# A four-layer transformer with mixtures of experts: who copies the chosen experts' weights, and when owners and biases are read

## The edit

VectorE copies blocks 1 to 3 of every dynamic group, ScalarE still block 0, GpSimd none. The owners are read into registers by loads of four at a time, VectorE's right after it has computed them, and its three copies of the first dynamic group come ahead of the first combine copies. TensorE transposes the combine matrix for the next group in the middle of a group's down matmuls, not after them. The bias rows are transposed and written out in attention 0, not at the start of M0. The weights of attention 3 are loaded ahead of those of M2.

```diff
@@ sync engine @@
+                    if n == 2:
+                        load_attn(3)
                     if n < 3:
                         for p in range(2 if n else 0, 4):
                             load_w1(n, p)
...
-                        load_attn(3)
...
-                    sp.wait_ge(w1c_pool, done)
-                    sp.wait_ge(w1c_dve, 2 * done)
+                    sp.wait_ge(w1c_dve, 3 * done)
@@ gpsimd @@
-            pool.memset(rw1[CR:P, :, 768:2 * 768], 0.0).then_inc(pad_ready, 1)
...
+                if n == 0:
+                    pool.wait_ge(q_rel_pool, TT)
+                    for e in range(E):
+                        pool.memset(rw1[CR:P, e, 768:2 * 768], 0.0).then_inc(pad_ready, 1)
+                        pool.wait_ge(pad_ready, e + 1)
...
-                ids = [pool.value_load(owner[0:1, 4 + g:5 + g], min_val=0, max_val=E - 1) for g in range(4)]
...
-                w1_copy(0)
...
-                w2_copy(0)
-                for d in range(1, 4):
-                    w1_copy(d)
-                    w2_copy(d)
@@ scalar @@
+                if n == 0:
+                    act.wait_ge(b1T_ready, 2)
+                    act.dma_start(b1_rows[:, 0:E * CHUNKS].rearrange("i r n -> r i n"), b1T[0:E * CHUNKS]).then_inc(b1_out, 16)
+                    act.dma_start(b1_rows[2, E * CHUNKS:], b1T[E * CHUNKS:, 2]).then_inc(b1_out, 16)
...
+                if m == 0:
+                    act.wait_ge(b1_out, 32)
+                    act.wait_ge(pad_ready, E)
+                    act.dma_start(rw1[CR:CR + 1, :, 768:2 * 768], b1_row(0, 0, E)).then_inc(b1_row_in, 16)
...
-                ids = [act.value_load(owner[0:1, g:g + 1], min_val=0, max_val=E - 1) for g in range(4)]
+                _, ids = nc.values_load_multi_w_load_instructions(owner[0:1, 0:4], engines=[mybir.EngineType.Activation], min_val=0,
+                                                                  max_val=E - 1)
@@ tensor @@
+                        if kind != "shared" and c == (0 if glu else HB) and r + 1 < ROUTED[m]:
+
+                            turn_combine(r + 1)
...
                 for r in range(ROUTED[m]):
-                    if r:
-                        turn_combine(r)
-                        if r + 1 < ROUTED[m]:
-                            up(sh + r + 1)
+                    if r and r + 1 < ROUTED[m]:
+                        up(sh + r + 1)
@@ vector @@
+                    dve.wait_ge(owner_ready, OPEN[m] + 1)
+                    _, ids1 = nc.values_load_multi_w_load_instructions(owner[0:1, 4:8], engines=[mybir.EngineType.DVE], min_val=0, max_val=E - 1)
+                    _, ids2 = nc.values_load_multi_w_load_instructions(owner[0:1, 8:12], engines=[mybir.EngineType.DVE], min_val=0, max_val=E - 1)
+                    _, ids3 = nc.values_load_multi_w_load_instructions(owner[0:1, 12:16], engines=[mybir.EngineType.DVE], min_val=0, max_val=E - 1)
+                    ids = (*ids1, *ids2, *ids3)
                     if glu:
                         glu_hidden(sh)
+                    w1_copy(0, 0)
+                    w1_copy(0, 1)
+                    w1_copy(0, 2)
                     combine_turned(0)
-                    ids = [dve.value_load(owner[0:1, 8 + g:9 + g], min_val=0, max_val=E - 1) for g in range(8)]
-                    w1_copy(0, 0)
...
                         if d < 4:
                             w1_copy(d, 0)
+                            w1_copy(d, 1)
                         turned(r)
                         if glu and r + 1 < ROUTED[m]:
                             glu_hidden(sh + r + 1)
                         if d < 4:
-                            w1_copy(d, 1)
-                        group_out(r)
+                            w1_copy(d, 2)
                         if r + 1 < ROUTED[m]:
                             combine_turned(r + 1)
+                        group_out(r)
                         if 1 <= d - 1 < 4:
                             w2_copy(d - 1, 0)
                             w2_copy(d - 1, 1)
+                            w2_copy(d - 1, 2)
```

More of the change, by code:

```diff
@@ L209, in metaformer_kernel @@
         B_S, B_PT, B_O, B_PROJ = ((6, 7), (0, 1)), (2, 3), (4, 5, 4), (6, 7)
-        B_LN, B_WARM, B_B1T = (7, 6), 0, 1
+        B_LN, B_WARM, B_B1T = (7, 6), 0, 5
         B_HP, B_HT, B_TAIL, B_SUM, B_GT = ((0, 1), (2, 3)), (5, 6), 7, 4, 3
@@ L260, in metaformer_kernel @@
         xd2_psum, xd2_act, xd2_dve = sem("dynamic_tokens_psum"), sem("dynamic_tokens_act"), sem("dynamic_tokens_dve")
-        w1c_act, w1c_pool, w1c_dve = sem("block_w1_copied_act"), sem("block_w1_copied_pool"), sem("block_w1_copied_dve")
-        w2c_act, w2c_pool, w2c_dve = sem("block_w2_copied_act"), sem("block_w2_copied_pool"), sem("block_w2_copied_dve")
+        w1c_act, w1c_dve = sem("block_w1_copied_act"), sem("block_w1_copied_dve")
+        w2c_act, w2c_dve = sem("block_w2_copied_act"), sem("block_w2_copied_dve")
         hp_psum, hp_ready = sem("hidden_psum"), sem("hidden_ready")
@@ L454, in _ @@
                     sp.wait_ge(w1c_act, done)
-                    sp.wait_ge(w1c_pool, done)
-                    sp.wait_ge(w1c_dve, 2 * done)
+                    sp.wait_ge(w1c_dve, 3 * done)
                     if n == 0:
-                        sp.wait_ge(b1_out, 16)
+                        sp.wait_ge(b1_out, 32)
                         load_b1_rows(1)
@@ L462, in _ @@
                     sp.wait_ge(w2c_act, done)
-                    sp.wait_ge(w2c_pool, done)
-                    sp.wait_ge(w2c_dve, 2 * done)
+                    sp.wait_ge(w2c_dve, 3 * done)
                 elif n == 2:
@@ L477, in _ @@
                     sp.wait_ge(w1c_act, DYN0[4])
-                    sp.wait_ge(w1c_pool, DYN0[4])
-                    sp.wait_ge(w1c_dve, 2 * DYN0[4])
+                    sp.wait_ge(w1c_dve, 3 * DYN0[4])
                     for p in range(4):
@@ L482, in _ @@
                     sp.wait_ge(w2c_act, DYN0[4])
-                    sp.wait_ge(w2c_pool, DYN0[4])
-                    sp.wait_ge(w2c_dve, 2 * DYN0[4])
+                    sp.wait_ge(w2c_dve, 3 * DYN0[4])
                     for p in range(4):
@@ L508, in _ @@
             pool.memset(gates[:, :, E:E + 1], 1.0).then_inc(pool_ready, 1)
-            pool.wait_ge(pool_ready, 5)
-            pool.memset(rw1[CR:P, :, 768:2 * 768], 0.0).then_inc(pad_ready, 1)
-            pool.wait_ge(pad_ready, 1)
             pool.memset(lnm[:, :], 0.0).then_inc(thirds_ready, 1)
@@ L569, in moe @@
                     return
-                pool.wait_ge(owner_ready, OPEN[m] + 1)
-                ids = [pool.value_load(owner[0:1, 4 + g:5 + g], min_val=0, max_val=E - 1) for g in range(4)]
[L572 to L589, removed]
-                w1_copy(0)
                 pool.wait_ge(part2_ready, OPEN[m] + 1)
@@ L731, in moe @@
                     act.activation(expl[:, t, :], logits[:, t, :], ACT.Exp, bias=nmax_l[:, t:t + 1]).then_inc(expl_ready, 1)
[L733 to L736, removed]
                 def hidden(g):
@@ L814, in _ @@
             for k, (kind, n) in enumerate(BLOCKS):
-                if k == 1:
-                    b1_turned()
                 x_transposed(k, LN_WEIGHT.get((kind, n)))
@@ L829, in x_transposed @@
                 moe_next = BLOCKS[k][0] == "moe"
[L830 to L835, removed]
                 stay_warm(13 if BLOCKS[k] == ("attn", 3) else 5)
@@ L1026, in scales @@
                     pe.wait_ge(rwide_ready, 4 * (GROUPS * n + g + 1))
+                    if n == 0 and g == 0:
+                        pe.wait_ge(b1T_ready, 2)
                     if g:
@@ L1034, in attn @@
                 pe.wait_ge(kT_dve, kT_copies(n, False))
+                if n == 0:
+                    pe.wait_ge(b1_in, 48)
+                    for i in range(3):
+                        rows = MOE[(0, 1, 3)[i]]["n"] * CHUNKS
+                        ins = pe.transpose(bank[B_B1T][0:rows, i * P:(i + 1) * P], b1[:, i, 0:rows], ident)
+                    ins.then_inc(b1T_psum, 1)
                 stay_warm(3, B_PT[0])
@@ L1149, in up @@
                         pe.wait_ge(w1c_act, d + 1)
-                        pe.wait_ge(w1c_pool, d + 1)
-                        pe.wait_ge(w1c_dve, 2 * (d + 1))
+                        pe.wait_ge(w1c_dve, 3 * (d + 1))
                     for b in range(2):
@@ L1196, in down @@
                         pe.wait_ge(w2c_act, d + 1)
-                        pe.wait_ge(w2c_pool, d + 1)
-                        pe.wait_ge(w2c_dve, 2 * (d + 1))
+                        pe.wait_ge(w2c_dve, 3 * (d + 1))
                     for c in range(chunks):
@@ L1470, in attn @@
                 row_max(1)
+                if n == 0:
+                    dve.wait_ge(b1T_psum, 1)
+                    dve.tensor_copy(b1T[0:E * CHUNKS, 0:2].rearrange("p i n -> p (i n)"), bank[B_B1T][0:E * CHUNKS, 0:2 * P]).then_inc(b1T_ready, 1)
+                    dve.tensor_copy(b1T[:, 2], bank[B_B1T][0:9 * CHUNKS, 2 * P:3 * P]).then_inc(b1T_ready, 1)
```

(14 more changed lines are left out.)

## The computation

```python
BLOCKS = (("attn", 0), ("moe", 0), ("attn", 1), ("moe", 1), ("attn", 2), ("attn", 3), ("moe", 2), ("moe", 3), ("moe", 4))
# one mixture: 8 experts, each token goes to its best two
logits = einsum('btc,ce->bte', x, Wg); gates, top_idx = top_2(softmax(logits))
h = act(einsum('btc,ech->bteh', x, W1) + b1)      # 192 -> 768
y = einsum('bteh,ehc->btec', h, W2) + b2          # 768 -> 192
out = einsum('bte,btec->btc', gates, y)
```

## Baseline

| | |
|---|---|
| median of three runs | 498.44 us |
| profiled execution, its own time | 503.69 us |
| its span | 501.8 us |
| mean granted TensorE clock | 0.937 |
| PE busy | 427.8 us (85%) |
| DVE busy | 256.7 us (51%) |
| ACT busy | 177.1 us (35%) |
| POOL busy | 110.1 us (22%) |
| POOL copies into sw1 (L581) | 16 of 1918 ns |
| DVE copies into sw1 (L1621) | 32 of 1033 ns |
| chain that ended last | PE 61%, issue 11%, DVE 7%, DMA 6% |
| on that chain: bias rows to DRAM (b_rows<-b1T) | 9.29 us from 49.51 |
| on that chain: weights of attention 3 (wproj) | 9.29 us from 270.86 |

### Profiler output for the unedited kernel

How to read it: one execution, slowest core, us unless ns; L and a number is a source line. 1 busy time by engine, 2 the same in 40 slices (tenths; PEclk the granted TensorE clock), 3 DMA queues, 4 the chain that set the end, 5 groups by cost and what they waited for, 6 DMA issues and landing times.

```text
span 501.8 us, 9675 instructions
## 1 busy us (share of the span) xinstructions
PE 427.8 (85%) x3763; PEld 283.0 (56%) x3763; DVE 256.7 (51%) x661; ACT 177.1 (35%) x428; POOL 110.1 (22%) x145
## 2 busy tenths in 40 slices
PE   6799796778899989778999979999996977986976
PEld 5677643446576744346677757566653544653434
DVE  4675606643565537544475485422524645454452
ACT  1286122432167242332294293221442522322421
POOL 7601251320001251221001111200250222141220
PEclk9799978979999998889999999999998979998787
DMA  5299800007189300034299102189420007910000
GB/s 152 53 283 339 241 2 1 2 1 191 66 210 379 107 1 1 1 91 101 93 219 379 32 0 87 19 275 344 129 72 2 1 1 196 304 67 0 1 1 17
DMA packets 22683, 56.01 MB, mean 112 GB/s; under 512 B 4219, under 2 KB 7254, under 8 KB 22639
## 3 DMA queue, kind: packets, MB, share of 16 engines
q1 hardware_dynamic: 22452, 55.29, 37.2%
q10 hardware_dynamic: 187, 0.11, 0.1%
HBM read 53.21 MB, written 2.18 MB: 110 GB/s over the span
## 4 chain that ended last, share of the span: by engine, by line
PE 61%; issue 11%; DVE 7%; DMA 6%; SPq 5%; ACT 5%; DVEq 4%; POOL 2%; ACTq 0%; POOLq 0%
PE bank L1172 20%; PE bank L1213 10%; PE bank L1183 4%; PE bank L1245 4%; DVEq L1665 3%; ACT sw L682 3%; DMA wproj<-in_A_wproj_dram 3%; PE bank L1001 2%; PE bank L851 2%; PE bank L974 2%; DMA b_rows<-b1T 2%; PE bank L888 2%; PE bank L1238 2%; PE bank L1017 2%; PE bank L883 1%
## 5 line engine op out<-in xcount | busy, mean ns | idle before, releaser
L1172 PE MATMUL bank<-sw,qT 65*32 65x384 f32 (+1 forms) x512 | 56.3, 589 | 26.4 <-issue 18.1
L759 ACT ACTIVATE hT<-bank 128x384 f32<-128x384 f32 x34 | 16.5, 491 | 138.2 <-PE bank L1183 137.7
L1621 DVE COPY sw<-rw 128x1536 f32 x32 | 33.1, 1033 | 47.6 <-PE bank L1172 27.4
L851 PE MATMUL bank<-warm 128*128 128x256 f32 x204 | 51.7, 395 | 1.2 <-DVE warm L1710 1.2
L1172 PEld LDWEIGHTS bank<-sw,qT 65*32 65x32 f32 (+1 forms) x512 | 19.4, 125 | 52.9 <-issue 52.9
L682 ACT ACTIVATE sw<-bank,nmax 128x256 f32<-128x256 f32 (+1 forms) x96 | 43.7, 493 | 11.0 <-DVE nmax L1447 6.7
L581 POOL COPY sw<-rw 128x1536 f32 x16 | 30.7, 1918 | 70.3 <-PE bank L1172 56.1
L851 PEld LDWEIGHTS bank<-warm 128*128 128x128 f32 x204 | 38.1, 197 | 5.5 <-DVE warm L1710 1.2
L1172 PE MATMUL bank<-rw,qT 128*32 128x384 f32 (+3 forms) x320 | 36.2, 531 | 4.5 <-issue 3.6
L1213 PE MATMUL bank<-rw,hT 128*32 128x192 f32 (+1 forms) x432 | 27.8, 365 | 12.7 <-DVE hT L1634 10.6
L589 POOL COPY sw<-rw 128x1152 f32 (+1 forms) x16 | 16.8, 1049 | 94.4 <-PE bank L1213 94.4
(11 more groups left out here) (188 smaller groups left out, 740.4 us busy)
## 6 DMA issues: line engine op xcount, KB each, us to landing
rw<-in_M_w_dram SPq DMA_DIRECT2D x16, 1152.0 KB, 16.3
rw<-in_M_w_dram SPq DMA_DIRECT2D x16, 768.0 KB, 8.2
rw<-in_M_w_dram SPq DMA_DIRECT2D x20, 384.0 KB, 9.5
rw<-in_M_w_dram SPq DMA_DIRECT2D x8, 576.0 KB, 11.4
wqkv<-in_A_wqkv_dram SPq DMA_DIRECT2D x4, 432.0 KB, 6.4
rel_scratch<-sw SPq DMA_DIRECT2D x4, 372.0 KB, 2.3
wproj<-in_A_wproj_dram SPq DMA_DIRECT2D x4, 288.0 KB, 7.4
sw<-rel_scratch SPq DMA_DIRECT2D x10, 96.0 KB
```

The source lines that it names most:

```text
L759: act.activation(hT[:, b * 384:(b + 1) * 384], bank[B_HT[b]][:, 0:384], ACT.Copy).then_inc(hT_act, 1)
L851: pe.matmul(bank[b][:, 0:T], warm[:, 0:P], warm[:, :], start=True, stop=True)
L1172: ins = pe.matmul(to, tokens, weights, start=(c == 0), stop=(c == KC - 1))
L1621: dve.tensor_copy(sw1[:, 2 + i], rw1[:, bass.ds(ids[4 * i + d], 1), :].rearrange("p a n -> p (a n)")).then_inc(w1c_dve, 1)
```

## Forecast, written ahead of the run

TensorE was taken to bound the mixtures, except while waiting for copied weights. The terms summed to 37 us, less 4 us for VectorE falling behind: 498.4 - 33 = 465 us, range 453 to 480.

## Timing with the edit

The kernel now needs 11.5% less time.

The changed kernel takes 441.86 us (median of ten runs, 439.04 to 445.12); the kernel before, run beside it, 501.21 us (496.08 to 509.69). By these medians it is 59 us less, where 33 us were forecast. Some executions of a kernel take a few per cent longer at a lower clock, and the ratio of 0.885 (95% interval 0.8805 to 0.890) leaves them out: without four such executions the median of before is 499.3 us, so that the change gives about 57 us.

A forecast was written before the change was run, and what follows sets the result against it.

The forecast's parts named there:

- Why GpSimd came late: Dynamic groups: GpSimd's sw1 copy stands behind its sw2 copy of the group before, so up starts 3.01 us late.
- waits called issue: Before the up matmuls (L1172): 21.7 us of TensorE waits labelled issue, all taken to be waits for GpSimd's copies.
- The lower clock behind the gaps: Matmuls after TensorE's waits run slower: 5 us to recover behind GpSimd's gaps, 3 us behind VectorE's register-load waits.
- VectorE as the new limit: Dynamic groups: VectorE's 7.2 us per group exceeds TensorE's 6.6, so a gap of 3 gives back about 2.3 us.
- VectorE falling behind: Whole kernel: 4 us taken off the summed 37 us gain because VectorE might not keep up.
- Owner loads: Four mixtures: three loads of four while VectorE is idle recover 8 of 14.5 us of waits, plus 3 of clock.
- Combine transposes: Mixtures: issuing the combine transposes earlier gives 2 us.
- Bias rows: Start of M0: moving the bias rows away gives 2 us, since the first up there waited for them.
- The weights of attention 3: Attention 3: loading its weights earlier gives under 1 us, as warm-up matmuls cover their landing.
- The strongest way to the other side: First groups and every down: VectorE's longer queue holds TensorE 2 to 3 us, cancelling the gain, at about 500 us.

## Looking back

### Why the direction was right and the size was wrong

**The outcome and its main cause.** The kernel went from 501.2 to 441.9 us. In each of four mixtures TensorE had stood waiting three times: twice for expert weights that GpSimd copied, 22.5 us in all, and once for VectorE behind its single register loads, 14.5 us in all. Behind most of these waits it ran at a lower clock. The change removed both: between the profiled executions idle time fell by 36.3 us and the busy time of the same 3763 matmuls by 26.0 us. Put back alone, GpSimd's copies of block 1 made it 488.1 us. With the same copies put back and TensorE kept busy through the gaps by warm-up matmuls of the gap's length it was 464.2 us: 22.3 us is the waiting, 23.9 us the clock behind it, each uncertain by a few us. So the main cause of the gain is that the gaps are gone, and about half of what a gap cost lay in the slow matmuls behind it.

**Why GpSimd came late: right.** The prediction put it down to the sw1 copy for a group standing behind the sw2 copy of the group before in GpSimd's queue. With GpSimd doing only the sw1 copy the time was 441.3 us, that of the change, though this copy still took 2.27 us. One reading was off: of the 21.7 us of waits called issue, all of which were laid to GpSimd, 3.6 us stood ahead of static groups, which read no copied weights. The sum counted only the six gaps of 3.0 us and the two in M4. With the rest of the change in, taking the sw2 copy alone off GpSimd would have been enough.

**The lower clock behind the gaps: the step that failed most.** It was given 5 us behind the gaps and 3 us behind VectorE's waits, 8 in all. The profile already had the evidence: clock 0.87 to 0.94 in the four mixtures, and behind five of eight gaps up matmuls of 4.05 to 4.55 us against 2.79 us. Even the one pair of rows that was read, an up matmul group of 4.05 us behind a gap against 2.79 us, makes 1.26 us a gap and 10 us for eight. And more ran slow than the up: the transposes behind two of the gaps (1.54 instead of 0.88 us), and the down matmuls behind a wait for VectorE (24 in 1.90 instead of 1.18 us). Measured in place of the 8 us: 23.8 us of busy time in the four mixtures, and 2.5 in attention 0. With the GpSimd copies put back a group took 13.5 us, 3.4 of them gap; with the gap filled 10.2; without the gap 6.7. On the clock the Trainium skill, "TensorE: Matmul & The Clock Gate", section "Why this matters for your kernels", says to leave no long idle gaps between bursts of matmuls, since the clock then returns to its lower level. The trace agrees, with a granted clock of 0.54, nearly all of it the lower level, in the 7.5 us after an idle stretch of 3.4 us. In the kernel before, whose gaps were 2.2 to 3.0 us, it went either way: three of eight ups behind a gap took 2.79 us, two of them behind gaps of 3.0 us, while one behind a gap of 2.2 us took 4.55. With GpSimd's copies put back, and gaps of 2.6 to 3.4 us, all eight were slow.

**VectorE as the new limit: wrong in three of the four mixtures.** It was given 7.2 us of work per group against 6.6 of TensorE's, so a gap of 3 us was to give back 2.3, and another 4 us were taken off for VectorE falling behind, which charges the same shortfall twice. The gaps gave back their 22.5 us whole, where 14 and 3 were counted. In M1 VectorE was busy for 5.92 us of a 6.67 us group, and TensorE had no idle time in it. The three sw2 copies had been priced like sw1 copies, 2.9 us; they took 2.09 us, 0.70 each. The trace of before had both prices: two such copies took 1.43 us for the first dynamic group of M1, 0.72 each, and 3.16 us for the second, beside GpSimd's copies. With GpSimd back on its copies two of VectorE's took 3.55 us. Taking GpSimd away made these copies cheaper. In M4 the prediction was right in kind: there TensorE waits 0.6 to 0.8 us for VectorE's sw1 copies in three groups, 2.2 us in all.

**Owner loads: right in kind, too small.** Eight single loads had cost 4.9 us of VectorE's time; 8 us of waits and 3 us of clock were expected back. Three loads of four take 3.07 us in a stretch in which TensorE has work, and the 14.5 us of waits have given way to 1.4 us for the combine copies there. With twelve loads one at a time, after the first combine copies, the kernel took 475.4 us: the loads took 7.33 us and TensorE waited 7.5. Against the changed kernel this is 33.5 us more, and GpSimd's copies put back cost 46.2. The two do not add up to the gain of 59, since each is the loss with all else changed. How the 59 us divide between the two stays open.

**Attention 0: left out.** Nothing was forecast there, and 6.5 us came. GpSimd had been clearing part of rw1 for 5.21 us, and a small VectorE operation that met it took 4.94 us instead of 0.26. The change moved that memset behind the relative positions and cut it in eight. With the memset back at the start in one piece the operation took 5.05 us, attention 0 6.8 us more, and the kernel 445.6 us, 3.8 us more.

**The small terms.** Combine transposes: 2 us expected, 1.5 us by the medians with the old order put back (443.4 us), within the spread. Bias rows: 2 us expected; the first up matmuls of M0 start 11.6 us after the layer norm instead of 12.5, so 0.9 us. TensorE still waits 2.3 us there for something that the profile does not name; that it is the bias row, whose transfer is issued at 46.40 under the weight loads, is likely and not shown. The weights of attention 3: under 1 us expected, and no gain is seen; attentions 2 and 3 together took 74.8 us instead of 73.8.

**The strongest way to the other side** was that VectorE's longer queue would hold TensorE at every down. What was left of it was 3.5 us of waits for sw2 in four places and the 2.2 us in M4.

### What to carry to other kernels

Count a gap on TensorE with what it does to the matmuls behind it: here a 3.4 us gap cost 6.8 us, and filling it with warm-up matmuls of its own length gave back half; filled with twice as many, it gave back nothing (490.9 us against 488.1 with the gaps empty). When one engine prepares operands for two stages, look at the order in its queue first: a copy whose input is free early should not stand behind one that waits for a later event. Price a copy from rows in which no other engine works beside it if the change takes that engine away, and read every long instruction of a usually short kind as a wait for someone.

### What the runs showed of the hardware that was not expected

- A VectorE operation of 0.26 us took 4.94 and 5.05 us in two kernels, each time until just after a GpSimd memset of 5.21 us ended. GpSimd's sw1 copy, issued 0.02 us after a VectorE copy of 0.96 us, took 2.27 us, and the next VectorE copy 1.76 us. The Trainium skill, "SBUF — State Buffer", section "Who interferes with whom", says that GpSimd shares a pair of ports with VectorE in the faster modes that its copies and scalar operations can enter, that the one that issues first holds the pair for its whole instruction, and that the other waits in full; both cases agree, with these numbers.
- A register load of one owner took VectorE 0.6 us (7.33 us for twelve), a load of four 1.0 us (3.07 us for three).
- The lower clock does not come in the gap but behind it: the granted clock reads 1.00 in the 3.4 us of idle time and 0.54 in the 7.5 us after.
